# Mixture-of-experts stage: 160 rows as 128 and 32 column quarters, row loads apart from the adds, four weight buffers

## The chip, the cores and the metric

One NeuronCore of a Trainium2 chip runs the whole kernel as one program. The metric is the device time of one execution in microseconds; less is better. The engines are TensorE (PE, its weight loads PEld), VectorE (DVE), ScalarE (ACT), GpSimd (POOL) and the queue of SyncE (SP), which here only issues DMAs.

## The reference

A state-space kernel makes 4,096 tokens of 512 features (16 sequences of 256), attention with rotary embedding and a mixture of experts follow. What matters here is the last part:

```python
# D=512, I=256, E=32, K=4; T=4096 tokens; C = ceil(1.25*T/E) = 160
topk_idx, topk_w = _router(x, router_w, e_bias)
...
pos = jnp.arange(T * K) - group_start[e_sorted]
valid = pos < C                               # the first 160 tokens of each expert
dest = e_sorted * C + jnp.where(valid, pos, 0)
...
Xp = x[slots_token].reshape(E, C, d)
G = jnp.einsum('ecd,edi->eci', Xp, W_gate)
U = jnp.einsum('ecd,edi->eci', Xp, W_up)
Y = jnp.einsum('eci,eid->ecd', jax.nn.silu(G) * U, W_down)
Yf = Y.reshape(EC, d) * slots_w[:, None]
out = jnp.zeros((T, d), x.dtype).at[slots_token].add(Yf)
shared = jax.nn.silu(x @ shared_gate.T) * (x @ shared_up.T) @ shared_down.T
return (out + shared).reshape(b, s, d)
```

## The kernel before, in words

Four stages follow each other on every engine: `state_space`, `attention`, `feed_forward` (router and shared expert, 8 blocks of 512 tokens) and `experts`. Order is written out by hand: each engine has a program, and semaphores join them.

In `feed_forward` a block's tokens `xn` lie as 128 partitions x 4 x 528 floats: 512 features, then the token's number (`XTOK`), its four experts (`XEXP`) and their weights (`XWT`). GpSimd scatters each of these rows with 16 indirect DMAs a block (L991) into `slot_rows` in HBM, at `expert * 160 + place`; a token beyond the 160th, and a slot that nobody fills (`FAR`), fall out by the bounds check. The last two blocks' scatters end the stage.

`experts` then runs over 32 experts. For each, SP loads its 160 rows as two halves of 80 partitions into `xg`, one of four buffers (RY=4), and its weights `wg`, `wu`, `wd` (512 KB each) into one of three (R=3). TensorE transposes the rows (`turn_x`, L1459: 4 column blocks x 2 halves) into `px`, DVE copies them to `xT` (L1547), TensorE forms gate and up in plain float32 (`up`, L1472: weights stationary, 160 columns moving). ScalarE applies silu, DVE multiplies to `hf`. The down product is made in split form: ScalarE and DVE split `wd` and `hf` into a rounded part (`wdh`, `hh`) and a rest (`wdl`, `hl`), and TensorE runs three products of 512 columns for each of 2 blocks and 2 halves (L1486, 12 in all) into the banks `py`. ScalarE scales `y` by the routing weight (L1521), and GpSimd adds `y` into `out` in HBM with two indirect DMAs of 80 rows (L1438), whose index is the token column inside `xg`. Since tokens occur with several experts, `add(e)` waits until `add(e-1)` has landed.

TensorE's order is up(e), turn_x(e+1), down(e-1). SP's order is written out too, with these waits:

```python
def load_rows(sp, e):
    if e >= RY:
        sp.wait_ge(y_added[e % RY], (e // RY - 1) * 32 + 32)   # add(e-4) has landed
    sp.dma_start(xg[:, e % RY], slot_view[:, e]).then_inc(x_loaded[e % RY], 16)
...
for e in range(R, NE):
    load(sp, e)                 # wg, wu after up(e-3); wd after wd of e-3 is split
    if e + 1 >= RY and e + 1 < NE:
        load_rows(sp, e + 1)
```

Of the kernel before, what the change touches and what calls it, by code (L numbers as in the profile page):

```python
# [15 lines left out]
P = 128  # L16
# [15 lines left out]
HALF = CAP // 2  # L32
# [3 lines left out]
R, RY, RX = 3, 4, 3  # L36
XTOK, XEXP, XWT, XW = D, D + 1, D + 5, D + 16
TQ = 4
# [851 lines left out]
def feed_forward(nc, sem, tensors, banks, links, h2_dram, rw_in, bias_in, ident, tri_in, ones_in, iota_in, shared_w,  # L890
# [33 lines left out]
    def load_x(sp, n):  # L924
        sp.dma_start(xn[n % RX][:, :, 0:D], block_of(hrows, n)).then_inc(x_in[n % RX], 16)

    def pool_bare(pool):
        nc.gpsimd.memset(bare[:, 0:D], 0.0).then_inc(bare_set, 1)
        nc.gpsimd.memset(bare[:, XTOK:XTOK + 1].bitcast(I32), FAR).then_inc(bare_set, 1)
        nc.gpsimd.memset(bare[:, XEXP:XW], 0.0).then_inc(bare_set, 1)  # L930

    def sp_clear(sp, k):
        sp.wait_ge(bare_set, 3)
        sp.dma_start(slot_rows.rearrange("(k c p) d -> p k c d", p=P, c=CLEARED)[:, k],
                     bare[:].unsqueeze(1).to_broadcast([P, CLEARED, XW])).then_inc(rows_cleared, 16)
# [4 lines left out]
    def sp_head(sp):  # L940
        load_x(sp, 0)
        for dst, src in ((rw, rw_in), (bias, bias_in), (tri, tri_in), (ones, ones_in), (iota, iota_in)):
            sp.dma_start(dst[:], src[:]).then_inc(small_in, 16)
        sp.wait_ge(x_in[0], 16)
        sp_weights(sp, 2)
# [18 lines left out]
    def pool_program(pool):  # L964
# [11 lines left out]
        pool.wait_ge(pool_set, 2)  # L976

# [16 lines left out]

        def name_tokens(n):
            if n >= RX:
                pool.wait_ge(x_in[n % RX], n // RX * 16 + 16)
            g.tensor_copy(xn[n % RX][:, :, XTOK].bitcast(I32), tok[:, n * TQ:n * TQ + TQ]).then_inc(tok_set, 1)
            if n < RX:
                g.memset(xn[n][:, :, XWT + TOPK:XW], 0.0).then_inc(tok_set, 1)  # L1000
# [25 lines left out]
    def turn_x(pe, n, cs):  # L1026
        pe.wait_ge(xn_ready, n * TQ + TQ)
        for c in cs:
# [4 lines left out]
            for q in range(TQ):  # L1033
                last = nc.tensor.transpose(tp[b][:, q * P:(q + 1) * P], xn[n % RX][:, q, c * P:(c + 1) * P], ident[:])
# [161 lines left out]
    def statistics(dve, n):  # L1196
        dve.wait_ge(x_in[n % RX], n // RX * 16 + 16)
        for q in range(TQ):
            ch.did(v.bn_stats(stat[:, q, :], xn[n % RX][:, q, 0:D]))
# [6 lines left out]
    def normalise(dve, n):  # L1206
        dve.wait_ge(rstd_ready, n + 1)
        for q in range(TQ):
            row_ = xn[n % RX][:, q, 0:D]
            v.tensor_scalar(row_, row_, mv[:, q, 0:1], rstd[:, q:q + 1], ALU.subtract, ALU.mult).then_inc(xn_ready, 1)  # L1210
# [61 lines left out]
    def dve_program(dve):  # L1272
# [5 lines left out]
        def pick_expert(n, k):  # L1278
            ch.wait(dve)
            first_best(dve, cand[:, k % 2], xn[n % RX][:, :, XEXP + k], oh[:, k], sc[:], 0, NE)  # L1280
# [3 lines left out]
        def weigh(n):  # L1284
# [12 lines left out]
            v.tensor_scalar(xn[n % RX][:, :, XWT:XWT + TOPK], wsel[:], ROUTE_SCALE, None, ALU.mult).then_inc(wt_ready, 1)  # L1297
# [86 lines left out]
def experts(nc, sem, tensors, banks, gate_in, up_in, down_in, ident, slot_rows, out):  # L1384

    wg, wu, wd, wdh, wdl, xg, weight, share_, xT, sg, hf, hh, hl, y = tensors
    px, pg, pu, py = banks
    share_ready, weight_ready = sem("share_ready"), sem("weight_ready")
# [6 lines left out]
    slot_view = slot_rows.rearrange("(e h s) d -> s e h d", h=2, s=HALF)  # L1395
    stage = Stage()

    def load_rows(sp, e):
        if e >= RY:
            sp.wait_ge(y_added[e % RY], (e // RY - 1) * 32 + 32)  # L1400
        sp.dma_start(xg[:, e % RY], slot_view[:, e]).then_inc(x_loaded[e % RY], 16)

    def load(sp, e):
# [4 lines left out]
        sp.dma_start(wu[:, k], up_in[:, e]).then_inc(gu_loaded[k], 16)  # L1408
        if e >= R:
            sp.wait_ge(wd_ready, e - R + 1)  # L1410
        sp.dma_start(wd[:, k], down_in[:, e]).then_inc(d_loaded[k], 16)

    def sp_head(sp):
        for e in range(R):
            load(sp, e)

    def sp_program(sp):
# [6 lines left out]
        for e in range(R, NE):  # L1424
            load(sp, e)
# [22 lines left out]
    def pe_program(pe):  # L1448
# [4 lines left out]
        def turn_x(e):  # L1453

            pe.wait_ge(xT_ready, e)
            pe.wait_ge(x_loaded[e % RY], e // RY * 16 + 16)
# [19 lines left out]
        def down(e):  # L1476
# [22 lines left out]
    def act_program(act):  # L1499
        A = nc.scalar.activation  # L1500

        def hidden(e):
# [9 lines left out]
            A(hh[:, u], hf[:, u], ACT.Copy).then_inc(hh_ready, 1)  # L1512

        def scale(e):
# [3 lines left out]
            act.wait_ge(weight_ready, e + 1)  # L1518
# [11 lines left out]
    def dve_program(dve):  # L1530
        v = nc.vector

        def weights(e):
            k = e % RY
            dve.wait_ge(x_loaded[k], e // RY * 16 + 16)
            dve.wait_ge(y_ready, max(e - RY + 1, 0))
            v.scalar_tensor_tensor(share_[:, e % 2], xg[:, k, :, XEXP:XEXP + TOPK], float(e - NE),
                                   xg[:, k, :, XWT:XWT + TOPK], ALU.is_equal, ALU.mult).then_inc(share_ready, 1)
            dve.wait_ge(share_ready, e + 1)
            v.tensor_reduce(weight[:, k], share_[:, e % 2], AX.X, ALU.add).then_inc(weight_ready, 1)  # L1540

        def turn_x(e):
# [3 lines left out]
            for k in range(2):  # L1546
                last = v.tensor_copy(xT[:, e % 2, 2 * k:2 * k + 2, :], px[k][:])  # L1547
            last.then_inc(xT_ready, 1)

        def body(e):  # L1550
# [7 lines left out]
            v.tensor_tensor(hl[:, u], hf[:, u], hh[:, u].bitcast(F32), ALU.subtract).then_inc(h_ready, 1)  # L1558

        turn_x(0)  # L1560
        weights(0)
        turn_x(1)
        for e in range(NE):
# [11 lines left out]
def build(nc, c_in, params, wqkvo, rope_tab, ident_in, identb_in, mask_in, rw_in, bias_in,  # L1575
# [5 lines left out]
    with ExitStack() as ctx:  # L1581
# [19 lines left out]
             ("hhe", [P, 2, NI, CAP], F32R), ("hle", [P, 2, NI, CAP], F32R), ("y", [HALF, RY, 2, D], F32),  # L1601
             ("xg", [HALF, RY, 2, XW], F32)])
# [15 lines left out]
             ("bare", [P, XW], F32)],  # L1618
            [("xn20", [P, TQ, XW], F32), ("xh2", [P, NG, TB], F32R), ("xl2", [P, NG, TB], F32R), ("rw", [P, NG, NE], F32),
# [8 lines left out]
             ("slotf", [P, TQ, TOPK], F32), ("slots", [P, 2, TQ, TOPK], I32), ("tok", [P, NT], I32),  # L1628
             ("sg", [P, 2, TB], F32), ("hf", [P, 2, TB], F32), ("ys", [P, 2, D], F32), ("xn21", [P, TQ, XW], F32),
             ("hres2", [P, TQ, D], F32), ("xn22", [P, TQ, XW], F32), ("hh", [P, NG, TB], F32R), ("hl", [P, NG, TB], F32R),  # L1630
             ("wg", [P, R, NG, DI], F32), ("wu", [P, R, NG, DI], F32), ("wd", [P, R, NI, D], F32),
             ("weight", [HALF, RY, 2], F32), ("share_", [HALF, 2, 2, TOPK], F32)])
        (xn20, xh2, xl2, rw, rwh, rwl, bias, tri, ones2, iota, stat2, mv2, vare2, half2, rstd2, lgT, score, sc, ga, gs, gpick,
         gmask, gcand, best, cand, oh_, picked, chosenb, place, carry, wsel, wsum, slotf, slots, tok, sg, hf, ys, xn21, hres2,
         xn22, hh, hl, wg, wu, wd, weight, share_) = later

        def banks(*plan):
            with ExitStack() as own:
# [11 lines left out]
        px0, px1, eg0, eu0, eg1, eu1 = [b[:, 0:2 * CAP].rearrange("p (k c) -> p k c", k=2) for b in ebanks[:6]]  # L1650

        links = (sem("s_full"), sem("exp_done"), sem("pta_free"), [sem(f"pj_free{i}") for i in range(2)], sem("h2_stored"))
        moe = experts(nc, sem, (wg, wu, wd, *wd_split, late[-1], weight, share_, *late[:-1]),
                      ([px0, px1], [eg0, eg1], [eu0, eu1], ebanks[6:]), gate_in, up_in, down_in, ident, slot_rows, out)
# [105 lines left out]
```

## Time and profile before

| | |
|---|---|
| runs | 1513.57, 1513.45, 1511.98 us; median 1513.45 |
| profiled execution | 1510.08 us, of which span 1508.3 |
| busy in the span | PE 86%, PEld 70%, DVE 69%, ACT 46%, POOL 30% |
| chain that ended last | PE 51%, DVE 16%, DMA 12%, ACT 11%, issue 5%, POOL 3% |
| expert stage | first transposes 1202.47, last add issued 1498.64 |

The profile is of one execution. A chain names, step by step, the work that let the next work begin, back from the last instruction; "issue" in it is time in which an engine waited for nothing that is shown. Idle time in brackets or behind a bar is that of the engine just before the instruction, with what ended it. Matmuls overlap their neighbours, so the starts of two instructions tell more of their pace than the duration of one. L with a number is a line of the kernel.

### The profile page before, as it was taken

The page shows a single profiled execution, that of the slowest core. Times are in us where ns is not written, and L with a number is a line of the kernel's source. Part 1 is how long each engine was busy: PE and PEld are TensorE (multiplying, and loading weights), DVE is VectorE, ACT ScalarE, POOL GpSimd, SP SyncE. Part 2 cuts the span into 40 slices and gives each one's busy share as a digit, 9 for nine tenths or more (in the row PEclk, how much of TensorE's full clock was granted, in tenths as well). Part 3 has the DMA queues.
Part 4 walks back from the last instruction along what each step waited for, and adds up shares of the span by engine and source line. Part 5 has one row for each costly group of instructions (what it writes and reads, how often), then busy time and mean ns, then how long its engine had stood idle before and what let it go on. Part 6 is the DMA issues. An engine that isn't in the chain of part 4 may idle for free.

```text
span 1508.3 us, 24312 instructions
## 1 busy us (share of the span) xinstructions
PE 1303.1 (86%) x8529; PEld 1049.6 (70%) x8576; DVE 1044.4 (69%) x2740; ACT 696.2 (46%) x2024; POOL 446.4 (30%) x472
## 2 busy tenths in 40 slices
PE   0776699999999999999996699999998598998884
PEld 0665477777777777777774577777776487787773
DVE  8984578887878787888874678999999233333331
ACT  1993265665555656565653533333332123333332
POOL 2993211111101111111011014555557422233222
PEclk9998699999999999999997799999999799999998
DMA  4364455444445544433336123622221246677773
GB/s 151 73 124 91 100 148 144 131 135 137 136 144 162 163 126 113 126 113 107 103 85 186 51 77 136 245 94 92 89 87 60 66 144 222 213 245 230 240 231 83
DMA packets 104473, 203.63 MB, mean 135 GB/s; under 512 B 23697, under 2 KB 40593, under 8 KB 103456
## 3 DMA queue, kind: packets, MB, share of 16 engines
q1 hardware_dynamic: 78384, 165.68, 36.4%
q0 software_dynamic: 24688, 35.35, 8.9%
q8 instruction: 69, 1.13, 0.3%
q10 hardware_dynamic: 1280, 1.05, 0.3%
q14 instruction: 52, 0.43, 0.1%
HBM read 105.02 MB, written 81.07 MB: 123 GB/s over the span
## 4 chain that ended last, share of the span: by engine, by line
PE 51%; DVE 16%; DMA 12%; ACT 11%; issue 5%; POOL 3%; SPq 2%; ACTq 0%; POOLq 0%; DVEq 0%
PE pj L747 15%; DMA out_h<-y,xg 7%; PE pj L758 6%; PE pg L1023 4%; PE py L1124 4%; PE pu L1023 4%; PE pta L815 3%; ACT turned L151 2%; ACT scaled L150 2%; PE s L799 2%; DVE p L652 2%; DMA xg<-slot_rows 2%; DVE tl L592 2%; POOL out_h L1438 2%; PE ptb L815 2%
## 5 line engine op out<-in xcount | busy, mean ns | idle before, releaser
L747 PE MATMUL pj<-wh_qkv,xh 128*128 128x512 f32 x384 | 162.8, 424 | 16.6 <-DVE tl L592 9.0
L480 POOL DMA_DIRECT2D stack<-tl x128 | 63.9, 505 | 361.4 <-DVE tl L592 358.0
L747 PE MATMUL pj<-wh_qkv,xl 128*128 128x512 f32 x384 | 153.6, 400 | 0.0
L747 PE MATMUL pj<-wl_qkv,xh 128*128 128x512 f32 x384 | 153.3, 399 | 0.0
L1438 POOL DMA_INDIRECT out_h<-y,xg x64 | 89.8, 1404 | 212.7 <-ACT y L1521 107.8
L1547 DVE COPY xTe<-px 128x320 f32<-128x320 f32 x64 | 28.4, 486 | 176.8 <-PE px L1459 176.8
L991 POOL DMA_INDIRECT slot_rows<-xn,slots x128 | 126.7, 990 | 49.2 <-issue 37.8
L652 DVE TENSOR_SCALAR p<-p,rden 128x128 f32<-128x128 f32 (+1 forms) x512 | 135.8, 318 | 6.8
L514 ACT ACTIVATE p<-s,nbias 128x128 f32<-128x128 f32 x256 | 90.5, 369 | 101.9 <-DVE nbias L642 101.9
L331 PE MATMUL psk<-q,cw 64*64 64x128 f32 x1024 | 65.8, 279 | 61.1 <-DVE q L284 59.1
L331 PEld LDWEIGHTS psk<-q,cw 64*64 64x64 f32 x1024 | 58.8, 136 | 67.9 <-POOLq L316 46.2
L747 PEld LDWEIGHTS pj<-wh_qkv,xh 128*128 128x128 f32 x384 | 74.1, 193 | 40.6 <-DVE tl L592 15.6
L815 PE MATMUL pta<-ident,p 128*128 128x128 f32 x512 | 80.1, 280 | 16.7 <-DVE p L652 16.5
L747 PEld LDWEIGHTS pj<-wh_qkv,xl 128*128 128x128 f32 x384 | 74.2, 193 | 17.4
L1472 PE MATMUL peg<-xTe,wg 128*128 128x160 f32 x512 | 78.0, 307 | 8.5 <-DMA wu<-in_up 6.4
L1472 PEld LDWEIGHTS peg<-xTe,wg 128*128 128x128 f32 x512 | 73.8, 194 | 16.1 <-issue 11.3
L747 PEld LDWEIGHTS pj<-wl_qkv,xh 128*128 128x128 f32 x384 | 74.5, 194 | 13.0
L815 PEld LDWEIGHTS pta<-ident,p 128*128 128x128 f32 x512 | 62.0, 144 | 29.7 <-DVE p L652 23.1
L544 ACT ACTIVATE pt<-pta 128x512 f32<-128x512 f32 x128 | 76.8, 600 | 10.6 <-PE pta L815 9.8
L542 ACT ACTIVATE pt<-ptb 128x512 f32<-128x512 f32 x64 | 38.1, 596 | 93.4 <-PE ptb L815 93.4
L1472 PE MATMUL peu<-xTe,wu 128*128 128x160 f32 x512 | 75.3, 300 | 0.0
L1472 PEld LDWEIGHTS peu<-xTe,wu 128*128 128x128 f32 x512 | 71.9, 191 | 0.0
(222 smaller groups left out, 3572.7 us busy)
## 6 DMA issues: line engine op xcount, KB each, us to landing
stack<-th SPq DMA_DIRECT2D x252, 128.0 KB, 3.9
stack<-tl POOLq DMA_DIRECT2D x128, 128.0 KB, 3.8
wg<-in_gate SPq DMA_DIRECT2D x32, 512.0 KB, 4.3
wu<-in_up SPq DMA_DIRECT2D x32, 512.0 KB, 6.0
wd<-in_down SPq DMA_DIRECT2D x32, 512.0 KB, 7.0
slot_rows<-bare SPq DMA_DIRECT2D x8, 1320.0 KB, 6.8
xg<-slot_rows SPq DMA_DIRECT2D x32, 330.0 KB, 3.6
hres<-h_dram SPq DMA_DIRECT2D x16, 512.0 KB, 5.0
```

Of the source, the lines that this page charges most:

```text
L331: last = nc.tensor.matmul(psk[n % 2][rows, m, :], w[rows, i % 3, r, j].rearrange("p a c -> p (a c)"), q[rows, i % 3, r, j], start=(r == 0) ...
L480: g.dma_start(stack[t.other][part * DH:(part + 1) * DH, k, h].bitcast(F32), tl[h * DH:(h + 1) * DH, k].bitcast(F32)).then_inc(low_stacked, 16)
L514: last = A(dst, src, ACT.Exp, bias=nbias[:, u, h:h + 1], accum_out=den[:, u, h:h + 1])
L544: A(dst, pta[:], ACT.Copy).then_inc(pta_free, 1)
L652: last = v.tensor_scalar(p[:, h], p[:, h], rden[:, u, h:h + 1], None, ALU.mult)
L747: last = mm(dst, a, b, start=(m == 0), stop=(m == len(parts) - 1))
L758: last = mm(pj[u][:], x_, y, start=(m == 0), stop=(m == len(parts) - 1))
L815: last = nc.tensor.transpose(dst[:, h, :], src[:, h, :], ident[:])
L991: g.indirect_dma_start(slot_rows[:, :], bass.IndirectOffsetOnAxis(slots[:, n % 2, q, k:k + 1].bitcast(U32), 0), xn[n % RX][:, q, :], None, ...
L1023: last = nc.tensor.matmul(dst, a, b, start=(m == 0), stop=(m == len(parts) - 1))
L1438: g.indirect_dma_start(out[:, :], bass.IndirectOffsetOnAxis(xg[:, k, h, XTOK:XTOK + 1].bitcast(U32), 0), y[:, k, h, :], None, bounds_check ...
L1472: last = mm(dst[:, k, :], w[:, e % R, c, k * P:(k + 1) * P], xT[:, u, c, :], start=(c == 0), stop=(c == NG - 1))
```

## The change

The 160 rows of an expert are no longer 80 + 80. Rows 0 to 127 fill all partitions. The remaining 32 rows (`REST`) are packed: their four column quarters of 128 features (`QP`=4) lie on the four quarters of the partitions. To make this possible each token row in `xn` and in `slot_rows` is laid out as four pieces of 128 features, each followed by its own copy of token, experts and weights (`QW` = 144 floats; a row is 576 floats instead of 528). In down, the first 128 rows keep the split products (6 instead of 12); the 32 rows use `hf` and `wd` unsplit in plain float32, 8 products whose outputs of 32 partitions x 128 columns lie at partitions 0, 32, 64 and 96 of one bank. `hh` and `hl` are kept only for the 128 rows.

The adds take their index from a tensor `dest` of its own, computed by DVE for every expert (token, and token x 4 + quarter), and the routing weight from `weight`, now also kept for every expert. `xg` is therefore free once its transposes and this small work are done. Rows are loaded with 5 DMAs instead of 1. The weights have four buffers instead of three, and the loads of `wd` stand apart from those of `wg` and `wu`, waiting for the down product of four experts back. In the router stage x is loaded by four DMAs a block, the metadata is copied to the three other pieces, and GpSimd fills two small constants.

```diff
-R, RY, RX = 3, 4, 3
-XTOK, XEXP, XWT, XW = D, D + 1, D + 5, D + 16
+R, RY, RX = 4, 4, 3
+QP, REST = D // P, CAP - P
+MTOK, MEXP, MWT, QW = P, P + 1, P + 5, P + 16
+XW = QP * QW
...
     def load_x(sp, n):
-        sp.dma_start(xn[n % RX][:, :, 0:D], block_of(hrows, n)).then_inc(x_in[n % RX], 16)
+        for q in range(TQ):
+            sp.dma_start(xn[n % RX][:, q, :, 0:P],
+                         hrows[:, n * TQ + q].rearrange("p (c d) -> p c d", d=P)).then_inc(x_in[n % RX], 16)
...
-            v.tensor_scalar(xn[n % RX][:, :, XWT:XWT + TOPK], wsel[:], ROUTE_SCALE, None, ALU.mult).then_inc(wt_ready, 1)
+            ch.step(dve, v.tensor_scalar(xn[n % RX][:, :, 0, MWT:MWT + TOPK], wsel[:], ROUTE_SCALE, None, ALU.mult))
+            dve.wait_ge(tok_set, n + 1 + min(n + 1, RX))
+            v.tensor_copy(xn[n % RX][:, :, 1:QP, MTOK:MWT + TOPK],
+                          xn[n % RX][:, :, 0:1, MTOK:MWT + TOPK].to_broadcast([P, TQ, QP - 1, 1 + 2 * TOPK])
+                          ).then_inc(wt_ready, 1)
...
     def load_rows(sp, e):
+        k = e % RY
         if e >= RY:
-            sp.wait_ge(y_added[e % RY], (e // RY - 1) * 32 + 32)
-        sp.dma_start(xg[:, e % RY], slot_view[:, e]).then_inc(x_loaded[e % RY], 16)
-
-    def load(sp, e):
+            sp.wait_ge(x_full, e - RY + 1)
+            sp.wait_ge(weight_ready, (e - RY + 1) * 2)
+        sp.dma_start(xg[:, k, 0:QP], slot_view[e, 0:P]).then_inc(x_loaded[k], 16)
+        for c in range(QP):
+            sp.dma_start(xg[c * REST:(c + 1) * REST, k, QP], slot_view[e, P:CAP, c]).then_inc(x_loaded[k], 16)
+
+    def load_gate_up(sp, e):
         k = e % R
         if e >= R:
             sp.wait_ge(gu_full, e - R + 1)
         sp.dma_start(wg[:, k], gate_in[:, e]).then_inc(gu_loaded[k], 16)
         sp.dma_start(wu[:, k], up_in[:, e]).then_inc(gu_loaded[k], 16)
+
+    def load_down(sp, e):
+        k = e % R
         if e >= R:
-            sp.wait_ge(wd_ready, e - R + 1)
+            sp.wait_ge(y_full, e - R + 1)
         sp.dma_start(wd[:, k], down_in[:, e]).then_inc(d_loaded[k], 16)
...
         for e in range(R, NE):
-            load(sp, e)
-            if e + 1 >= RY and e + 1 < NE:
-                load_rows(sp, e + 1)
+            if e - R + RY < NE:
+                load_rows(sp, e - R + RY)
+            load_gate_up(sp, e)
+            if e > R:
+                load_down(sp, e - 1)
+        load_down(sp, NE - 1)
...
+            pool.wait_ge(weight_ready, e * 2 + 2)
             pool.wait_ge(y_ready, e + 1)
-            for h in range(2):
-                g.indirect_dma_start(out[:, :], bass.IndirectOffsetOnAxis(xg[:, k, h, XTOK:XTOK + 1].bitcast(U32), 0),
-                                     y[:, k, h, :], None, bounds_check=T - 1, oob_is_err=False,
-                                     compute_op=ALU.add).then_inc(y_added[k], 16)
+            g.indirect_dma_start(out[:, :], bass.IndirectOffsetOnAxis(dest[:, e, 0:1].bitcast(U32), 0), ym[:, k, :], None,
+                                 bounds_check=T - 1, oob_is_err=False, compute_op=ALU.add).then_inc(y_added[k], 16)
+            g.indirect_dma_start(out_quarters, bass.IndirectOffsetOnAxis(dest[:, e, 1:2].bitcast(U32), 0), yr[:, k, :], None,
+                                 bounds_check=T * QP - 1, oob_is_err=False, compute_op=ALU.add).then_inc(y_added[k], 16)
...
-            for c in range(NG):
-                for h in range(2):
-                    last = nc.tensor.transpose(px[c // 2][:, c % 2, h * HALF:(h + 1) * HALF],
-                                               xg[:, e % RY, h, c * P:(c + 1) * P], ident[0:HALF, 0:HALF])
-            last.then_inc(x_full, 1)
+            for c in range(QP):
+                nc.tensor.transpose(px[0][:, c * P:(c + 1) * P], xg[:, k, c, 0:P], ident[:])
+            nc.tensor.transpose(px[1][:, 0:P], xg[:, k, QP, 0:P], ident[:]).then_inc(x_full, 1)
...
-            for h in range(2):
-                cols = slice(h * HALF, (h + 1) * HALF)
-                parts = [(a[:, u, k, cols], b[:, u, k, :]) for k in range(NI)
-                         for a, b in ((hh, wdh), (hh, wdl), (hl, wdh))]
-                for m, (a, b) in enumerate(parts):
-                    last = mm(py[h][0:HALF, :], a, b, start=(m == 0), stop=(m == len(parts) - 1))
+            parts = [(a[:, u, k, :], b[:, u, k, :]) for k in range(NI)
+                     for a, b in ((hh, wdh), (hh, wdl), (hl, wdh))]
+            for m, (a, b) in enumerate(parts):
+                mm(py[0][:], a, b, start=(m == 0), stop=(m == len(parts) - 1))
+            for k in range(NI):
+                for c in range(QP):
+                    last = mm(py[1][c * REST:(c + 1) * REST, 0:P], hf[:, u, k, P:CAP], wd[:, e % R, k, c * P:(c + 1) * P],
+                              start=(k == 0), stop=(k == NI - 1), skip_group_check=True)
             last.then_inc(y_full, 1)
...
-            for h in range(2):
-                last = A(y[:, k, h, :], py[h][0:HALF, :], ACT.Copy, scale=weight[:, k, h:h + 1])
-            last.then_inc(y_ready, 1)
+            A(ym[:, k, :], py[0][:], ACT.Copy, scale=weight[:, e, 0:1])
+            A(yr[:, k, :], py[1][:, 0:P], ACT.Copy, scale=weight[:, e, 1:2]).then_inc(y_ready, 1)
...
+            ch.did(v.scalar_tensor_tensor(share_[:, u], meta[:, :, MEXP:MEXP + TOPK], float(e - NE),
+                                          meta[:, :, MWT:MWT + TOPK], ALU.is_equal, ALU.mult))
+            ch.did(v.tensor_tensor(tokf[:, u], meta[:, :, MTOK], step[:], ALU.mult))
+            ch.wait(dve)
+            v.tensor_reduce(weight[:, e], share_[:, u], AX.X, ALU.add).then_inc(weight_ready, 1)
+            v.tensor_tensor(dest[:, e], tokf[:, u], quarter[:], ALU.add).then_inc(weight_ready, 1)
```

## Rows read from the trace of the kernel before

**Rows 1.** Windows of the expert stage: length, busy PE, PEld, DVE, ACT, POOL; clock, DMA share.

```profile
1340.00:1364.00 24.00, 24.00 (x165) 21.11 (x164) 9.42 (x21) 9.00 (x15) 9.08 (x7) 1.00 0.70 229
1364.00:1493.00 129.00, 109.84 (x706) 90.50 (x704) 43.27 (x96) 41.86 (x70) 40.23 (x30) 1.00 0.74 217
```

**Rows 2.** Chain of work, two stretches of the experts: start, us, what.

```profile
1321.92 6.66 DMA out_h<-y,xg
1328.60 3.50 DMA xg<-slot_rows
...
1332.97 4.34 PE pey L1486 x12
...
1342.22 2.78 PE pey L1486 x12
1345.00 2.17 PE peg L1472 x16
...
1349.34 0.56 PE px L1459 x8
...
1492.26 3.90 DMA out_h<-y,xg
```

**Rows 3.** Waits from 1202 us on: total, times, longest.

```profile
POOL out_h L1438 <- ACT y L1521: 107.8, 16, 26.8
POOL out_h L1438 <- DMA out_h<-y,xg: 95.2, 16, 7.8
...
PE px L1459 <- DMA xg<-slot_rows: 37.2, 22, 16.5
...
PE peg L1472 <- DMA wu<-in_up: 6.4, 7, 1.9
```

**Rows 4.** Timeline of GpSimd, the adds: start, us, operation, idle before.

```profile
1224.26 1.50 POOL L1438 DMA_INDIRECT out_h<-y,xg  x1 [26.79 <-ACT y L1521]
...
1339.55 1.40 POOL L1438 DMA_INDIRECT out_h<-y,xg  x1 [7.07 <-ACT y L1521]
...
1390.18 1.40 POOL L1438 DMA_INDIRECT out_h<-y,xg  x1 [5.93 <-DMA out_h<-y,xg]
1391.88 1.40 POOL L1438 DMA_INDIRECT out_h<-y,xg  x1 [0.30 <-issue]
...
1463.83 1.40 POOL L1438 DMA_INDIRECT out_h<-y,xg  x1 [6.87 <-DMA out_h<-y,xg]
...
1496.93 1.40 POOL L1438 DMA_INDIRECT out_h<-y,xg  x1 [3.28 <-DMA out_h<-y,xg]
```

**Rows 5.** Timeline of SP's queue, the row loads of the experts.

```profile
1198.72 1.79 SPq L1401 DMA_DIRECT2D xg<-slot_rows  x4
...
1230.17 0.33 SPq L1401 DMA_DIRECT2D xg<-slot_rows  x1
...
1343.92 0.33 SPq L1401 DMA_DIRECT2D xg<-slot_rows  x1
...
1399.77 0.33 SPq L1401 DMA_DIRECT2D xg<-slot_rows  x1
...
1472.09 0.33 SPq L1401 DMA_DIRECT2D xg<-slot_rows  x1
```

**Rows 6.** Timeline of TensorE at 60 us, then the chain at 935 us.

```profile
60.15 1.99 PE L331 MATMUL psk<-q,cw 64*64 64x128 f32 x32 [0.85 <-DVE q L284]
...
935.42 0.89 PE tp L1034 x8
...
941.91 2.76 PE tp L1023 x12
```

**Rows 7.** Groups by line: the page's, then 1157 to 1175, then the experts'.

```profile
L991 POOL DMA_INDIRECT slot_rows<-xn,slots x128 | 126.7, 990 | 49.2 <-issue 37.8
...
L1297 DVE TENSOR_SCALAR xn<-wsel 128x16 f32<-128x16 f32 x1 | 0.2, 178 | 0.0
...
L1521 ACT ACTIVATE y<-pey,weight 80x512 f32<-80x512 f32 x64 | 39.8, 671 | 6.8 <-PE pey L1486 6.8
```

More of the change, by code:

```diff
@@ L924, in load_x @@
     def load_x(sp, n):
-        sp.dma_start(xn[n % RX][:, :, 0:D], block_of(hrows, n)).then_inc(x_in[n % RX], 16)
+        for q in range(TQ):
+            sp.dma_start(xn[n % RX][:, q, :, 0:P],
+                         hrows[:, n * TQ + q].rearrange("p (c d) -> p c d", d=P)).then_inc(x_in[n % RX], 16)
     def pool_bare(pool):
-        nc.gpsimd.memset(bare[:, 0:D], 0.0).then_inc(bare_set, 1)
-        nc.gpsimd.memset(bare[:, XTOK:XTOK + 1].bitcast(I32), FAR).then_inc(bare_set, 1)
-        nc.gpsimd.memset(bare[:, XEXP:XW], 0.0).then_inc(bare_set, 1)
+        for cols, value in ((slice(0, P), 0.0), (slice(MTOK, MEXP), float(FAR)), (slice(MEXP, QW), 0.0)):
+            nc.gpsimd.memset(bare[:, :, cols], value).then_inc(bare_set, 1)
     def sp_clear(sp, k):
@@ L1033, in turn_x @@
             for q in range(TQ):
-                last = nc.tensor.transpose(tp[b][:, q * P:(q + 1) * P], xn[n % RX][:, q, c * P:(c + 1) * P], ident[:])
+                last = nc.tensor.transpose(tp[b][:, q * P:(q + 1) * P], xn[n % RX][:, q, c, 0:P], ident[:])
             last.then_inc(tp_full[b], 1)
@@ L1384, in experts @@
 def experts(nc, sem, tensors, banks, gate_in, up_in, down_in, ident, slot_rows, out):
-    wg, wu, wd, wdh, wdl, xg, weight, share_, xT, sg, hf, hh, hl, y = tensors
+    wg, wu, wd, wdh, wdl, weight, dest, share_, tokf, step, quarter, xT, sg, hf, hh, hl, ym, yr, xg = tensors
     px, pg, pu, py = banks
-    share_ready, weight_ready = sem("share_ready"), sem("weight_ready")
+    meta_chain, weight_ready, consts = sem("meta_chain"), sem("weight_ready"), sem("expert_consts")
     gu_loaded, d_loaded = [[sem(f"{name}{k}") for k in range(R)] for name in ("gu_loaded", "d_loaded")]
@@ L1424, in sp_program, with pool_consts @@
         for e in range(R, NE):
-            load(sp, e)
-            if e + 1 >= RY and e + 1 < NE:
-                load_rows(sp, e + 1)
+            if e - R + RY < NE:
+                load_rows(sp, e - R + RY)
+            load_gate_up(sp, e)
+            if e > R:
+                load_down(sp, e - 1)
+        load_down(sp, NE - 1)
+    def pool_consts(pool):
+        g = nc.gpsimd
+        values = ((step[:, 0:1], 1.0), (step[:, 1:2], float(QP)), (quarter[:, 0:1], 0.0),
+                  *[(quarter[c * REST:(c + 1) * REST, 1:2], float(c)) for c in range(QP)])
+        for k, (tile, value) in enumerate(values):
+            g.memset(tile, value).then_inc(consts, 1)
+            pool.wait_ge(consts, k + 1)
     def pool_program(pool):
@@ L1531, in dve_program, with weigh @@
         v = nc.vector
[L1533 to L1540, printed above, removed]
+        ch = Chain(meta_chain)
+        def weigh(e):
+            k, u = e % RY, e % 2
+            meta = xg[:, k, QP - 1:QP + 1]
+            dve.wait_ge(x_loaded[k], (e // RY + 1) * (QP + 1) * 16)
+            ch.did(v.scalar_tensor_tensor(share_[:, u], meta[:, :, MEXP:MEXP + TOPK], float(e - NE),
[4 more added lines that the diff above has]
+            v.tensor_tensor(dest[:, e], tokf[:, u], quarter[:], ALU.add).then_inc(weight_ready, 1)
         def turn_x(e):
@@ L1545, in turn_x @@
             dve.wait_ge(x_full, e + 1)
-            for k in range(2):
-                last = v.tensor_copy(xT[:, e % 2, 2 * k:2 * k + 2, :], px[k][:])
-            last.then_inc(xT_ready, 1)
+            v.tensor_copy(xT[:, e % 2, :, MAIN], px[0][:].rearrange("p (c s) -> p c s", c=QP))
+            v.tensor_copy(xT[:, e % 2, :, P:CAP], px[1][:, 0:P].rearrange("p (c s) -> p c s", c=QP)).then_inc(xT_ready, 1)
         def body(e):
@@ L1557, in body @@
             dve.wait_ge(hh_ready, e + 1)
-            v.tensor_tensor(hl[:, u], hf[:, u], hh[:, u].bitcast(F32), ALU.subtract).then_inc(h_ready, 1)
+            v.tensor_tensor(hl[:, u], hf[:, u, :, MAIN], hh[:, u].bitcast(F32), ALU.subtract).then_inc(h_ready, 1)
         turn_x(0)
-        weights(0)
+        dve.wait_ge(consts, NCONST)
+        weigh(0)
         turn_x(1)
@@ L1567, in dve_program @@
             if e + 1 < NE:
-                weights(e + 1)
-    stage.sp_head = sp_head
+                weigh(e + 1)
+    stage.sp_head, stage.pool_consts = sp_head, pool_consts
     stage.programs = Programs(sp_program, pool_program, act_program, dve_program, pe_program)
@@ L1649, in build @@
         ebanks = banks(*bank("px0", "px1", "peg0", "peu0", "peg1", "peu1", "pey0", "pey1"))
-        px0, px1, eg0, eu0, eg1, eu1 = [b[:, 0:2 * CAP].rearrange("p (k c) -> p k c", k=2) for b in ebanks[:6]]
+        eg0, eu0, eg1, eu1 = [b[:, 0:2 * CAP].rearrange("p (k c) -> p k c", k=2) for b in ebanks[2:6]]
         links = (sem("s_full"), sem("exp_done"), sem("pta_free"), [sem(f"pj_free{i}") for i in range(2)], sem("h2_stored"))
-        moe = experts(nc, sem, (wg, wu, wd, *wd_split, late[-1], weight, share_, *late[:-1]),
-                      ([px0, px1], [eg0, eg1], [eu0, eu1], ebanks[6:]), gate_in, up_in, down_in, ident, slot_rows, out)
+        moe = experts(nc, sem, (wg, wu, wd, *wd_split, weight, dest, share_, tokf, step, quarter, *late),
+                      (ebanks[0:2], [eg0, eg1], [eu0, eu1], ebanks[6:]), gate_in, up_in, down_in, ident, slot_rows, out)
         ffn = feed_forward(nc, sem, (stage_s[0], ws[1], ws[0], (xn20, xn21, xn22), hres2, xh2, xl2, sg, hf, ys, rw, rwh, rwl, bias,
```

53 lines of the change are left out of this document (28 added, 25 removed).

## The prediction

> **What bounds the kernel now.** I read the windows of the stage that the change rebuilds first, the 32 experts from 1202 us on, to see where TensorE doesn't fill it. In the 24 us from 1340 TensorE is busy 24.00 of 24.00; in the 129 us from 1364 only 109.84 of 129 [rows 1]. The chain of work says what stands between these two states. Around 1345 it is TensorE alone: pey (the down product) 2.78, peg and peu (gate and up) 4.34 between them, px (the transposes) 0.56, and the next pey would begin 7.68 us after the last one [rows 2]. A few us earlier the chain runs the other way: 6.66 us of add, then 3.50 of loading xg, and only then TensorE. So the add of expert e-4 must land before SP may load the rows of expert e into the same xg buffer, and TensorE waits for them. What it costs is in the waits: px waited 37.2 us for xg, of which 16.5 is the first load, so 20.7 us inside the stage; 6.4 more for wu [rows 3]. After such a gap the same work can also run slower: the pey that follows the load of 1328.60 took 4.34 instead of 2.78 [rows 2].
>
> The second loop is on GpSimd. An add waits until the add before it has landed, so adds form a chain of their own. In 16 of its waits GpSimd waited for the earlier add, 95.2 us, in 16 for y from ScalarE, 107.8, of which 26.8 was the start [rows 3]. The two loops have nearly one period. Adds start at 1224.26 (first) and 1496.93 (last): 272.7 us for 31 steps, **8.80 us an expert**, against 7.68 for TensorE alone [rows 2, 4]. What the add chain can do by itself: SP issues the next xg load at the moment when an add lands, and there are 28 such pairs, the first 1224.26 to 1230.17 (5.91), the last 1463.83 to 1472.09 (8.26), the shortest 1339.55 to 1343.92 (4.37), the longest 1390.18 to 1399.77 (9.59); their mean is 7.47 [rows 4, 5]. GpSimd starts its next add 0.77 after a landing (1492.26 + 3.90, then 1496.93) [rows 2, 4], so its own period is about 8.24. This is the number the forecast hangs on: freeing TensorE can't bring the stage below the add chain.
>
> **The change, part by part.**
> TensorE, each expert. Transposes: 8 of 80 rows (0.56) become 5 of 128 rows. The shared stage's transposes of that shape took 0.89 for 8, so 5 take 0.56: no change [rows 2, 6]. Gate and up stay at 4.34. Down: 12 matmuls of 512 columns (2.78) become 6 of them, 1.39, plus 8 unsplit float32 products of 128 columns, which this kernel's float32 products run as two instructions each (16 recorded for 8 written), so 16. Nothing here has their shape, 128 rows by 32 columns. From below, the first stage's 64 by 64 tiles: 32 instructions of 128 columns in 1.99, 0.062 each, 1.0 us in all. From above, peg's 2.17 for its 16 of 160 columns, 0.136 each. I take 0.095, between the two and scaled a little for 128 columns: 1.5. Changing to a 32-column shape and back seems nearly free: the twelve router matmuls of 32 columns took 2.76 against 2.78 for pey's twelve [rows 2, 6]. TensorE's period becomes 0.56 + 4.34 + 1.39 + 1.5 = 7.8 (7.3 to 8.5), about what it is. The gain is not in TensorE's work.
> The four 32-column outputs lie in four partition quarters. The Trainium skill, "TensorEngine Tiling (Array Packing)", Key Properties, says that such tiles run in parallel; as an estimate by that page, 16 x 0.111 / 4 would be 0.44 in place of 1.5 and the period 6.7. The first stage's row, two quadrants in turn at 0.062 each where a full transpose takes 0.111, leans to it [rows 6].
>
> Waits removed. Rows are now loaded once the transposes and the small DVE work of expert e-4 are done, gate and up after up(e-4), down after down(e-5). All of this is three experts ahead. The 20.7 us for xg, most of the 6.4 for wu and the slow pey behind some of the gaps go. The same loads (1.5 MB an expert) no longer start together at each landing, hence on top of the next add.
>
> The add chain, each expert. Two indirect adds remain, but each now has 128 rows in place of 80; the second has 512 bytes a row. One issue of 80 rows is 1.40 on GpSimd [rows 4]. If the time is fixed, nothing is added; if it goes by the row it is 2.24, 0.84 more, twice: 1.7. The scatter of 128 rows without adding takes only 0.99 [rows 7], so part of the 1.40 isn't rows. I take 1.8, the middle: +0.8. Against it, the second add carries 64 KB where it carried 160; at 1492, with no loads moving, an add needed 3.90 from its second issue to landing, 1.40 of it the issue [rows 2, 4]; I take 0.3 off (bounds 0 and 0.9). Third, the loads. That same unloaded add had a period of 1.70 + 3.90 + 0.77 = 6.37, while the 16 ended by a landing average 95.2/16 + 1.40 + 0.30 + 1.40 = 9.05 [rows 3, 4]. The 2.7 between them is what weights sent at the same moment cost. Spread over the period they still cost most of it; I take 0.8 off (bounds 0 and 1.8). Sum 8.24 + 0.8 - 0.3 - 0.8 = 7.9 (7.3 at one end, beyond 9.5 at the other).
> The Trainium skill, "DMA: Bandwidth & Descriptors", Queues, rings and completion order, says that an engine takes turns between rings packet by packet. By it an add shares at half speed whenever loads are there, and moving them brings little: 0 in place of 0.8 off, and the chain's period 8.7. This case's 7.88 (1391.88 to the landing at 1399.77) against 3.90 from second issue to landing is just that factor of two [rows 2, 4, 5].
>
> Chain and TensorE at 7.9 and 7.8, with four y buffers of slack between them: both pace the stage by turns, so I take **8.2 an expert**. 31 x 8.2 = 254.2 instead of 272.7, -18.5.
>
> Small terms. SP issues a row load in 0.45 (1.79 for 4); expert 0 now needs five, so its rows come 4 x 0.45 = 1.8 later [rows 5]. SP then has 20 row loads and 8 issues an expert, 3.6 us of 8.2, in the cover of buffers three experts deep; without that cover it would be 1.8 an expert. The router's last block gets one more dependent DVE copy ahead of the slots, as L1297's 0.18 plus its wait, 0.4, and in the last block GpSimd waits for it [rows 7]. The last add pays its two longer issues, 0.8. Together +3.0. Loading x in four DMAs of 512-byte runs, the seven constant fills on GpSimd, wider rows in the scatter and two more small DVE operations an expert I put at nothing: GpSimd and SP wait there, DVE is busy a third of the stage (43.27 of 129) [rows 1]. Uncovered they would be under 2 us together. y is scaled in one wide and one narrow step instead of two of 0.67 [rows 7]: some tenths earlier.
>
> Sum: span 1508.3 - 18.5 + 3.0 = 1492.8, with the 1.8 around it 1494.6. The profiled execution (1510.1) was 3.4 below the median 1513.45, so **1498**.
>
> **Rivals.**
> A, slower: the add chain takes over. GpSimd's issue goes by the row (+1.7) and the spread of loads returns nothing: 8.24 + 1.7 - 0.6 = 9.3 an expert, +15.5, with the 3.0: 1532. It decides from 8.7 an expert on, where the small terms are no longer paid. For it: each issue of 80 rows but the first takes the same 1.40 [rows 4], so something countable sets it. Against it: 0.99 for 128 rows in the scatter.
> B, faster: the quarters run in parallel and adds profit fully from spread loads; the chain's 7.7 paces: 8.80 to 7.7, -34, +3: 1482. For it: the first stage's row of 0.062.
> C, nothing: transfers fill the time anyway. The DMA share is 0.74 at about 9 us [rows 1]; the same transfers with twice the packets for rows would be above 0.85 at 8.2. Adds and weights then wait for each other at 8.6 to 8.8: 1507 to 1516.
>
> **From these to the numbers.** Forecast 0.44 (its own range 1488 to 1507), A 0.29, B 0.15, C 0.12. The range 1478 to 1526 takes in B's centre and the nearer half of A. A measurement tells about 0.2% (3 us) from no change: faster 0.61 (forecast, B, some of C), same 0.08, slower 0.31.
>
> **What would show it.** Right: px no longer waits for xg after the first; SP's row loads wait for TensorE, not for adds; GpSimd's issues 1.8; 16 quarter instructions in 1.5; starts of adds 8.2 apart. Wrong: GpSimd idle almost only for its own landings with issues above 2 (A); ScalarE then waits for landed adds ahead of scaling y and TensorE behind it for y.

## The result and the profile after

The changed kernel took 1472.24 us (1464.26 to 1479.83, four runs), beside 1512.72 for the kernel before: a ratio of 0.9731, 95% interval 0.9705 to 0.9757. In two later groups of runs, each with its own runs of before, it took 1482.80 (0.9843, 0.9826 to 0.9859) and 1483.69 (0.9830, 0.9807 to 0.9853). So the gain is real, 1.6 to 2.7% by the three medians. The forecast was 1498, its range ended at 1478. Direction right, size missed.

The profiled execution took 1472.49, span 1470.7. Where its 37.6 us against the span of before come from, by four moments of both traces: the first transposes of the experts begin at 1197.75 instead of 1202.47 (-4.7); from there to the first add 20.73 instead of 21.79 (-1.1); the 31 steps from first to last add 243.4 instead of 272.7 (-29.3, **7.85 an expert instead of 8.80**); from the last expert's first add issue to the end 8.83 instead of 11.37 (-2.5).

The windows of the expert stage (length, busy PE, PEld, DVE, ACT, POOL, granted clock, DMA share, GB/s) answer to [rows 1]:

```profile
1340.00:1364.00 24.00, 24.00 (x207) 21.06 (x206) 12.09 (x35) 8.18 (x16) 7.27 (x5) 1.00 1.00 319
1364.00:1461.00 97.00, 69.06 (x546) 59.05 (x544) 29.30 (x81) 26.37 (x50) 43.86 (x26) 0.85 0.63 164
```

TensorE is full up to 1375. In the same 24 us from 1340 the DMA engines are now 1.00 busy where it was 0.70. Only later TensorE runs dry.

The chain of work in the full stretch (start, us, what), for [rows 2]:

```profile
1304.47 0.44 PE px L1488 x4
1304.90 0.11 PE px L1489
1305.02 1.39 PE pey L1512 x6
1306.40 0.57 PE pey L1515 x16
1306.98 2.37 PE peg L1500 x16
1309.35 2.17 PE peu L1500 x16
```

Four transposes 0.44 and one 0.11, six full down products 1.39, sixteen quarter instructions **0.57**. From px at 1304.47 to the next at 1311.52 it is 7.05 us, where it was 7.68. The chain of the last third is another one:

```profile
1377.10 6.37 DMA out_h<-yr,dest
...
1384.60 1.50 issue
1386.10 7.55 DMA out_h<-yr,dest
...
1394.77 1.51 issue
1396.28 6.47 DMA out_h<-yr,dest
```

From 1377 on the chain is issue and landing of adds and nothing else: 1386.10 to 1396.28 is one whole expert, 10.2 us, one of the longest. Here TensorE waits too, behind ScalarE, which waits for a free y buffer. The waits from 1195 us on (total, times, longest), for [rows 3]:

```profile
POOL out_h L1466 <- DMA out_h<-yr,dest: 125.0, 29, 6.7
...
ACT ym L1550 <- DMA out_h<-yr,dest: 32.9, 10, 6.2
POOL out_h L1466 <- ACT yr L1551: 25.6, 1, 25.6
...
PE px L1488 <- DMA xg<-slot_rows: 17.5, 1, 17.5
...
PE pey L1512 <- ACT yr L1551: 8.0, 5, 3.0
```

The transposes wait for xg once, at the start, instead of 37.2 us. GpSimd waits for the landing of the add before in 29 cases, 125.0 us, instead of 16; ScalarE for landed adds 32.9, TensorE for ScalarE 8.0. The stall has moved from the row loads to the adds. The adds on GpSimd (start, us, idle before), for [rows 4]:

```profile
1218.48 1.61 POOL L1466 DMA_INDIRECT out_h<-ym,dest  x1 [25.64 <-ACT yr L1551]
...
1305.98 1.55 POOL L1466 DMA_INDIRECT out_h<-ym,dest  x1 [4.06 <-DMA out_h<-yr,dest]
1307.84 1.55 POOL L1468 DMA_INDIRECT out_h<-yr,dest  x1 [0.30 <-issue]
...
1396.28 1.97 POOL L1468 DMA_INDIRECT out_h<-yr,dest  x1 [0.31 <-issue]
...
1418.10 1.55 POOL L1466 DMA_INDIRECT out_h<-ym,dest  x1 [5.18 <-DMA out_h<-yr,dest]
...
1461.87 1.55 POOL L1466 DMA_INDIRECT out_h<-ym,dest  x1 [2.60 <-DMA out_h<-yr,dest]
1463.73 1.55 POOL L1468 DMA_INDIRECT out_h<-yr,dest  x1 [0.30 <-issue]
```

An issue of 128 rows takes 1.55 (1.40 for 80), now and then 2 or more; the mean of the 64 is 1.63.

The average of 7.85 hides two paces. The 24 steps from 1218.48 to 1418.10 take 8.32 each. The last seven, from 1418.10 to 1461.87, take 6.25 each: SP issued its last weight load at 1413, and the DMA share falls from 0.85 (1197 to 1375) to 0.44 (1410 to 1460). The kernel before loads weights until 1473 and has 8.81 and 8.76 in the same two groups of steps. So of the 29.3 us, 11.7 come from the first 24 steps and 17.6 from the last seven.

SP's queue at the start of the stage, for [rows 5], and what its row loads wait for:

```profile
1194.11 0.33 SPq L1412 DMA_DIRECT2D xg<-slot_rows  x1
1194.49 1.81 SPq L1414 DMA_DIRECT2D xg<-slot_rows  x4
```

```profile
SPq L1411 <- DVE dest L1572: 89.3, 27, 7.3
```

SP's wait for landed adds is gone; DVE's small work now releases the rows. The first five row loads start at 1194.11, and the transposes begin 3.64 later, where one load took 3.75. The page's DMA issues (KB each, us to landing) and its row of the scatter, for [rows 7]:

```profile
wd<-in_down SPq DMA_DIRECT2D x32, 512.0 KB, 6.3
...
xg<-slot_rows SPq DMA_DIRECT2D x32, 288.0 KB, 2.8
```

```profile
L994 POOL DMA_INDIRECT slot_rows<-xn,slots x128 | 128.9, 1007 | 49.4 <-issue 38.7
```

A row load of 288 KB lands in 2.8, and the page has the down weights at 6.3. The scatter of wider rows takes 1007 ns against 990 [rows 7]: that part cost next to nothing, as put down.

### The profile page after: what moved, and what is told of

It reads as the page before. It is cut to its first block, busy times and chain, and to the rows that moved or that the text cites. A ratio compares the mean times of both kernels' runs of the same rounds, so it can differ in the third digit from the quotient of the medians.

```text
span 1470.7 us, 25043 instructions
## 1 busy us (share of the span) xinstructions
PE 1267.2 (86%) x8800; PEld 1030.3 (70%) x8800; DVE 1049.0 (71%) x2812; ACT 683.7 (46%) x2024; POOL 464.0 (32%) x479
## 4 chain that ended last, share of the span: by engine, by line
PE 52%; DVE 13%; ACT 11%; issue 10%; POOL 7%; DMA 6%; SPq 2%; ACTq 0%; POOLq 0%; DVEq 0%
PE pj L748 15%; PE pj L759 6%; POOL slot_rows L994 5%; PE peg L1500 4%; DMA out_h<-yr,dest 4%; PE peu L1500 4%; PE pta L816 3%; PE pg L1026 3%; PE pu L1026 3%; ACT turned L152 3%; ACT scaled L151 2%; DVE p L653 2%; PE pey L1512 2%; DVE tl L593 2%; PE s L800 2%
## 5 line engine op out<-in xcount | busy, mean ns | idle before, releaser
L994 POOL DMA_INDIRECT slot_rows<-xn,slots x128 | 128.9, 1007 | 49.4 <-issue 38.7
L1578 DVE COPY xTe<-px 128x512 f32<-128x512 f32 x32 | 22.1, 692 | 127.0 <-PE px L1489 127.0
L1466 POOL DMA_INDIRECT out_h<-ym,dest x32 | 50.7, 1584 | 158.2 <-DMA out_h<-yr,dest 125.0
```

The costliest lines, as they stand in the source:

```text
L994: g.indirect_dma_start(slot_rows[:, :], bass.IndirectOffsetOnAxis(slots[:, n % 2, q, k:k + 1].bitcast(U32), 0), xn[n % RX][:, q].rearrange ...
L1466: g.indirect_dma_start(out[:, :], bass.IndirectOffsetOnAxis(dest[:, e, 0:1].bitcast(U32), 0), ym[:, k, :], None, bounds_check=T - 1, oob_i ...
```

## Experiments

Each was timed in three rounds beside runs of the kernel before; ratios are to those. Three groups: the first with the changed kernel at 1482.80, the second without it, the third with it at 1483.69.

**The changed kernel again** (first and third group).

> The changed kernel once more, beside the others on one chip. If its spread (1464 to 1480 in four runs) is of the kernel itself, the runs here spread as widely and the profile shows where; if the first 1200 us were only lucky in the one profile, the first transposes of the experts begin at about 1202 instead of 1197.8 and the time is 1476 or more.

> The changed kernel on the chip of the other three, for a comparison in the same session: 1472 to 1483.

1482.80 (1475.08 to 1486.13) and 1483.69 (1481.09 to 1486.31). The spread is the kernel's: before stayed within 1506 and 1515. The first transposes began at 1199.9 and 1202.5. Over the ten other profiles of this study, of either way to lay the rows, they began between 1197.3 and 1203.4, so the 4.7 us at the stage's start are not more than this variation. The period from first to last add was 7.87 and 7.94.

**Only the indices and the row loads set free, 80 + 80 rows, three weight buffers.** The part of the change that removes the wait, alone:

```diff
 def load_rows(sp, e):          # kernel before
     if e >= RY:
-        sp.wait_ge(y_added[e % RY], (e // RY - 1) * 32 + 32)
+        sp.wait_ge(x_full, e - RY + 1)
+        sp.wait_ge(weight_ready, e - RY + 1)
...
+v.tensor_copy(dest[:, e], xg[:, k, :, XTOK].bitcast(I32))
...
-bass.IndirectOffsetOnAxis(xg[:, k, h, XTOK:XTOK + 1].bitcast(U32), 0)
+bass.IndirectOffsetOnAxis(dest[:, e, h:h + 1].bitcast(U32), 0)
```

> The kernel before with 80 + 80 rows and three weight buffers, in which only the token indices stand in a tensor of their own and the row loads wait for transposes and weights instead of the add. Theory (the add landing was the only harmful wait): TensorE paces at 7.68 an expert, adds land in about 4.1 as with four buffers: 1470. Rival (four weight buffers are needed to take the loads out of the adds' way): loads still crowd, TensorE waits for wu now and then: 1485 or more.

> The kernel before with only the indices and the row loads set free of the add, beside the changed kernel. If the packing is worth nothing or costs, it is as fast or faster: 1468 to 1472, below the changed kernel here.

1470.26 (ratio 0.9718, 0.9701 to 0.9734), and again 1473.51 (0.9762, 0.9739 to 0.9784) in the group where the changed kernel took 1483.69 (0.9830). **This small part gives the whole gain and 10 us more.** The landings did not come down to the 4.1 that the expectation took over. Its chain, waits, and one window:

```profile
1306.17 2.79 PE pey L1487 x12
1308.95 2.17 PE peg L1473 x16
1311.13 2.17 PE peu L1473 x16
1313.30 0.56 PE px L1460 x8
```

```profile
POOL out_h L1439 <- DMA out_h<-y,dest: 131.8, 30, 7.5
...
PE px L1460 <- DMA xg<-slot_rows: 16.1, 1, 16.1
```

```profile
1250.00:1350.00 100.00, 100.00 (x679) 87.41 (x678) 43.10 (x104) 39.06 (x66) 40.03 (x26) 1.00 0.85 261
```

px to px is 7.69 (1305.61 to 1313.30): TensorE alone, 100 of 100 us busy. GpSimd waits 131.8 us for landings, and it costs nothing here, because its adds follow at 7.65, just within TensorE's pace. This pair of loops is nearly equal, as in the forecast, and no time is lost by turns: TensorE stays full. An add landed a median 4.8 after its issue, 6.2 in the kernel before. The same TensorE work, the same 1.40 issues: what was slow in the kernel before was neither engine but the loop between them.

**The same with four weight buffers and the down weights apart.**

```diff
-R, RY, RX = 3, 4, 3
+R, RY, RX = 4, 4, 3
...
+def load_down(sp, e):
+    k = e % R
+    if e >= R:
+        sp.wait_ge(y_full, e - R + 1)
+    sp.dma_start(wd[:, k], down_in[:, e]).then_inc(d_loaded[k], 16)
```

> The kernel before with 80 + 80 rows kept, but the token indices in a tensor of their own, row loads waiting for transposes and weights only, four weight buffers, and the down weights loaded apart. Theory: TensorE paces at 7.68 an expert, adds at about 7.9: 1484 to 1490. Rival that the removed wait is everything: 1475. Rival that the packing is everything: 1505 or more.

1469.70 (0.9753, 0.9736 to 0.9769), in the group where the changed kernel took 1482.80: 13 us faster than it. Adds now landed in a median of 4.1, and GpSimd waited for them only 22.4 us in 5 cases:

```profile
POOL out_h L1445 <- DMA out_h<-y,dest: 22.4, 5, 5.0
```

The fourth buffer and the separate down loads make the adds' way freer, and the end doesn't move, since TensorE paces. The rival of the expectation, that the removed wait is everything, held; my 1484 to 1490 did not.

**Packing alone:** packed rows, but three buffers, order and row wait as before.

```diff
-R, RY, RX = 4, 4, 3
+R, RY, RX = 3, 4, 3
...
-            sp.wait_ge(x_full, e - RY + 1)
-            sp.wait_ge(weight_ready, (e - RY + 1) * 2)
+            sp.wait_ge(y_added[e % RY], (e // RY - 1) * 32 + 32)
...
+            load_gate_up(sp, e)
+            load_down(sp, e)
+            if e + 1 >= RY and e + 1 < NE:
+                load_rows(sp, e + 1)
```

> The changed kernel with packed rows, but three weight buffers, the order of loads as before, and row loads that wait for the add of four experts back. Theory (the removed wait is everything, the packed adds cost more than the shorter TensorE work returns): no faster than before, 1508 to 1520. Rival (the packing gives part of the gain by itself): 1495 or less.

1522.91 (1.0074, 1.0051 to 1.0097): slower than before, and 3 above the expected range. Its waits:

```profile
POOL out_h L1463 <- DMA out_h<-yr,dest: 121.8, 20, 7.5
...
PE peg L1497 <- DMA wu<-in_up: 37.9, 27, 2.8
PE px L1485 <- DMA xg<-slot_rows: 36.1, 24, 16.2
```

TensorE waits for rows as in [rows 3] and 37.9 us for wu, where it was 6.4. The adds have a period of 9.32. One part of it can be read from SP's queue: each row load is now five issues, so wu is issued 2.7 us after the row load's start (1308.32 to 1311.02), where it was 0.9 (1230.17 to 1231.03). How much of the whole is the adds, the five row loads or the down weights, which the unsplit quarters hold until the down product is done, was not taken apart.

**The changed kernel with the old row wait** in its own order of loads.

```diff
-            sp.wait_ge(x_full, e - RY + 1)
-            sp.wait_ge(weight_ready, (e - RY + 1) * 2)
+            sp.wait_ge(y_added[e % RY], (e // RY - 1) * 32 + 32)
```

> The changed kernel, but the load of the rows of expert e waits again for the add of expert e-4. Theory (both the shorter TensorE work and the removed wait count): late landings stop TensorE again, the period goes from 7.85 to about 8.3, 1486. Rival that the removed wait is nearly everything: 8.7 an expert, 1500. Rival that the shorter TensorE work is everything: 1472 to 1476, and no waits of the transposes for rows.

1537.02 (1.0192, 1.0171 to 1.0213), worse than all three expectations. The chain shows why:

```profile
1301.75 5.57 DMA out_h<-yr,dest
1307.34 0.33 SPq L1411
1307.71 0.43 SPq L1413
...
1309.57 0.42 SPq L1419
...
1310.51 5.71 DMA wd<-in_down
...
1316.31 1.07 ACT wdh L1536
...
1321.17 1.55 POOL out_h L1465
```

In this order SP issues wd of the expert before behind the waiting row loads. ScalarE splits the wd of one expert ahead of scaling the y of the expert before. So add, five row issues, gate and up issues, wd's 5.71, its split on ScalarE and DVE, y and the add two experts on form one closed loop, 21.3 us here (first adds at 1299.88 and 1321.17); the mean period of the adds is 9.80. ScalarE waited 166.2 us for wd. It is no clean undoing of the wait, and the expectation had not named what stands behind it in SP's queue. Packing alone, above, is nearer to one, though its wd loads wait for the down product and no longer for the split.

**Without the second add.**

> The changed kernel without the second indirect add: the results of each expert's last 32 rows are not added. Theory (the add chain sets the end of the changed kernel): the chain's period falls below TensorE's 7.05, which then paces to the end, 31 x 7.05 = 219 in place of 243 to 250: 1452 to 1458. Rival (the transfers as a whole set it): 1470 or more.

1448.29 (0.9576, 0.9560 to 0.9592), 4 us below the expected range; period of the adds 6.96. The window from 1350:

```profile
1350.00:1400.00 50.00, 50.00 (x420) 44.86 (x419) 22.58 (x63) 19.06 (x36) 10.87 (x7) 1.00 0.94 303
```

TensorE is full here, where in the changed kernel it had 45.29 of the same 50 us (in the second profile of it). So the adds set the end of the changed kernel from 1375 on, and not the DMA share by itself: it is 0.94 here, and 0.92 in that profile.

**Second add of 32 rows of 2 KB** instead of 128 of 512 bytes.

```diff
-            A(yr[:, k, :], py[1][:, 0:P], ACT.Copy, scale=weight[:, e, 1:2]).then_inc(y_ready, 1)
+            for c in range(QP):
+                part = slice(c * REST, (c + 1) * REST)
+                last = A(yr[0:REST, k, c * P:(c + 1) * P], py[1][part, 0:P], ACT.Copy, scale=weight[part, e, 1:2])
+            last.then_inc(y_ready, 1)
```

> The changed kernel, but ScalarE writes the four quarters of y side by side onto 32 partitions, in four steps of 32 x 128 instead of one of 128 x 128, and the second add has 32 rows of 2 KB in place of 128 of 512 bytes. Theory (the second add's 128 rows lengthen the chain): issue well under 1.55, landing sooner, TensorE paces at 7.05 for longer: 1458 to 1466, below both kernels. Rival (the bytes and the crowd of weight loads count, not the rows): 1475 to 1483.

1473.61 (0.9742, 0.9725 to 0.9758); the changed kernel wasn't in this group, so the step from its 0.983 and 0.984 is indicated, not measured side by side. Issues of 128 and of 32 rows:

```profile
1456.96 1.55 POOL L1466 DMA_INDIRECT out_h<-ym,dest  x1 [2.92 <-DMA out_h<-yr,dest]
1458.82 1.33 POOL L1468 DMA_INDIRECT out_h<-yr,dest  x1 [0.30 <-issue]
```

1.55 and 1.33, with 1.40 for 80: as an estimate from the first two, a fixed 1.26 and 0.0023 a row, by which 80 rows would take 1.44. The period was 7.64 and a landing still took 4.8. Fewer, larger rows help a little; they don't bring the adds down to 7.05, and the time lies between the two expectations.

**Quarters made twice**, so that TensorE is slower.

```diff
+            for _ in range(2):
                 for k in range(NI):
                     for c in range(QP):
```

> The changed kernel with the 8 quarter products of each expert made twice, the second time over the first. If the quarters' column tiles run in parallel this adds 0.6 to TensorE's 7.05 an expert, and the weight loads come less densely. Theory (adds land later the denser the loads are, so TensorE's pace gains nothing): adds land sooner, in about 4.5 instead of 4.9, and the time is as for the changed kernel or a few us less. Rival (TensorE's shorter work is part of the gain): 10 to 18 us slower than the changed kernel.

```profile
1304.91 1.40 PE pey L1512 x6
1306.31 1.01 PE pey L1516 x32
1307.32 2.37 PE peg L1500 x16
```

32 instructions take 1.01, TensorE's period is 7.50. The time was 1475.62 (0.9767, 0.9739 to 0.9796), beside 1483.69 for the changed kernel (0.9830, 0.9807 to 0.9853): **more work on TensorE, and not slower**. The rival, 10 to 18 us slower, is refuted. That it is really faster is not shown: the next run, which adds no work, is 6 us below the changed kernel too, and the adds' period is 7.92 against 7.94 beside it. Of the 4.8 us between the two profiles, 3.0 lie ahead of the first transposes. The landing time I expected to fall did not: 4.9, as before. The DMA share from 1250 to 1350 is 0.85, against this for the changed kernel in the first group:

```profile
1250.00:1350.00 100.00, 100.00 (x836) 89.56 (x835) 45.84 (x128) 37.29 (x71) 40.04 (x25) 1.00 0.91 291
```

That slower loads free the adds is therefore not shown by this run: the first 24 steps take 8.26 each, against 8.38 in the changed kernel beside it.

**Order of the quarters exchanged**, both halves of one quarter before the next.

> The changed kernel with the loops of the quarter products exchanged: both halves of one quarter, four instructions in one column tile, come before the next quarter. If parallel tiles are why 16 of them take 0.57, neighbours in the same tile wait for each other: 16 take 1.0 or more, and the period becomes 7.5 (the time itself may stay, by the add chain). If each is just short, 0.57 stays.

```profile
1303.99 0.59 PE pey L1515 x16
```

0.59 for 16, no difference. By the expectation this speaks for instructions that are each just short, and against parallel tiles as the reason; 1477.95 (0.9786, 0.9753 to 0.9820).

**Eight y buffers** instead of four.

> The changed kernel with eight buffers for y instead of four. Theory: after 1375 TensorE is held only by full y buffers; with eight it goes on at 7.05, the weight loads end some 15 us earlier, and more of the adds run with nothing beside them: 1462 to 1468. Rival (the add chain takes the same time whatever runs beside it): 1472, only TensorE's end moves.

```profile
1350.00:1400.00 50.00, 50.00 (x420) 44.81 (x419) 22.59 (x63) 18.88 (x36) 19.75 (x11) 1.00 0.96 302
```

1480.59 (0.9818, 0.9802 to 0.9834), no different from the 1482.80 beside it. ScalarE no longer waits for landings, TensorE stays full until 1400, the DMA share from 1350 rises to 0.96, and the adds' period is 8.06 instead of 7.87. The first 24 steps of the adds take 8.54, the last seven 6.43. More slack lets TensorE run ahead and gives nothing back; my theory that an earlier end of the loads pays was wrong.

## Why the prediction was wrong, by its steps

- The bound, right in kind. The wait of row loads for landed adds was the harmful one; taking it away alone gave 0.9718 and 0.9762. Its number, 8.24, was no property of the adds: with four weight buffers the same 80 + 80 adds followed at 7.60, waiting for a landing in only 5 cases. "Freeing TensorE can't bring the stage below the add chain" is what the last third of the trace shows.
- TensorE's period, 7.8, was mis-sized: 7.05. The term is the quarters, 1.5 put down, **0.57 measured**. I took a middle between the first stage's 0.062 and peg's 0.136 each; the lower bound itself was above the truth. The Trainium skill's rule on column tiles ("TensorEngine Tiling (Array Packing)", Key Properties), with 0.44, gave the nearer number: the second sixteen of the doubled quarters cost 1.01 - 0.57 = 0.44. That parallel tiles are the reason is not shown, since exchanging the order changed nothing (0.59).
- The add chain, 7.9 put down, **7.85 measured**, is met by luck. The forecast took 0.8 off for spread loads. While loads ran, the 24 steps took 8.32: with the mean issue of 1.63 in place of 1.8 the sum without that 0.8 is 8.24 + 0.46 - 0.3 = 8.4. The average comes down to 7.85 only by the last seven steps at 6.25, which ran behind the last loads. The prediction had worked out 6.37 for a step without loads, but not that there would be seven of them.
- The step that failed is the next one: "Chain and TensorE at 7.9 and 7.8 ... both pace the stage by turns, so I take 8.2". With TensorE at 7.05 there were no turns. Up to 1375 TensorE ran full with the adds falling behind by up to four buffers, then the adds alone paced. Nor did a near tie cost anything where one was run: with 80 + 80 rows set free, TensorE at 7.69 was full, with the adds at 7.65 beside it. 254.2 put down, 243.4 measured: 10.8 us too much.
- The small terms, +3.0, came out as -3.6. Five row loads did not delay the transposes, which wait for all five: 3.64 from the first issue, against 3.75 with one. From the first transposes to the first add it was 1.1 shorter. The tail was 2.5 shorter instead of 0.8 longer. The router's extra copy can't be seen in the few us by which the stage's start varies. Together 6.6.
- The stage's start, 4.7 early in this one profile, is within the variation between profiles. 1492.8 - 10.8 - 6.6 - 4.7 = 1470.7, the span. The medians of the later groups, 1482.80 and 1483.69, are 14 to 15 us below the forecast.
- Rival A (slower, by the row) failed on its price: +0.15 an issue (+0.23 by the mean), not +0.84. But its mechanism is there: the packed adds do take over, and the changed kernel is 10 us above 80 + 80.
- Rival B, given 0.15, was the nearest: short quarters, and the add chain alone pacing, at 7.7 by its working and 7.85 to 7.94 as measured. Its two conditions, quarters in parallel and adds that profit fully from spread loads, are not shown. Its 1482 stands among the three medians of 1472, 1483 and 1484.
- C's crowding is also real, 0.90 and more of DMA share, and weighs on adds, not on TensorE: in the profiles of the changed kernel a step took 8.32 to 8.38 while loads ran and 6.25 to 6.43 after them.
- The Trainium skill's rule of turns between rings ("DMA: Bandwidth & Descriptors", Queues, rings and completion order) gave a chain of 8.7 and little gain from moving the loads. With 80 + 80 rows moving the loads did bring something: the landings fell from 6.2 to 4.8 and 4.1. With packed rows, whose loads came more densely (0.91 of DMA share against 0.85), its 0 in place of 0.8 off fits the 8.32 of the loaded steps better than my term did.

What stays open: why packing alone is slower than before by 0.7%, beyond the later issue of wu, and why packed adds are slower than 80 + 80. The two profiles of the third group differ by 10.8 us: 4.5 up to the first add, mostly the varying start; 11.8 in the first 24 steps (8.38 against 7.89); -2.7 in the last seven; -2.5 behind the last add. Whether the longer issues, the 128 short rows or the denser loads make the 11.8 was not taken apart; the run with 32 rows of 2 KB had 8.08.

## What to carry to other kernels

Look for the loop in which an engine's buffer is held only for a few bytes of index or metadata: copying these to a tensor of their own was worth 2.4 to 2.8% by itself, more than all the reshaping around it. When two loops have nearly one period, forecast each by itself and take the larger; add for "taking turns" only what a row shows. And before adding work to save time on the faster loop, ask whether it shortens the slower one.

## What the runs showed of the hardware

- An indirect add of 32, 80 and 128 rows takes GpSimd 1.33, 1.40 and 1.55 us; the number of rows counts little. The scatter of 128 rows without adding takes 1.0.
- The same pair of adds took 8.32 us a step beside weight loads and 6.25 behind them, in one profile (DMA share 0.85 and 0.44); five more profiles with these adds show 8.20 to 8.54 and 6.34 to 6.75.
- Sixteen float32 instructions of 128 columns into 32-column outputs at four partition quarters take 0.57, the next sixteen 0.44, and their order doesn't matter (0.59 with the loops exchanged), while one full transpose of 128 columns takes 0.11.
- The end after the last add's issue depends on its form: 7.0 us from the issue of 128 rows of 512 bytes (1463.73 to 1470.7), 7.2 for 128 rows of 2 KB (1439.66 to 1446.9, without the second add), 9.6 for 32 rows of 2 KB (1458.82 to 1468.4), 9.7 for 80 (1498.64 to 1508.3). By these four it is not the length of a row. I have no explanation.
